# Filler matmuls in tile 0, no early projections for tile 1, and a new table of lags, in a fused Mamba-2 and ternary-FFN kernel

## The diff under test

Three things. The six first input projections of tile 1 are no longer spread into `phase2` of tile 0; they stand behind it, interleaved with the FFN of tile 0. `keep_warm` puts matmuls whose result is not used ahead of each `tr` of tile 0 (nine) and of each weight sum (one); its other counts are 0, and the entry `turn_x1` is read nowhere. The tables of lags are replaced, with many entries for single steps of tile 0 gone.

```diff
-        PLAN += phase2(0, [], mixer(1)[:EARLY], ffw[11:])
+        PLAN += phase2(0, [], [], ffw[11:])
...
-            PLAN.append(("mix", t, EARLY))
-            PLAN += interleave(mixer(t)[EARLY + 1:], ffn[:-4])
+            began = EARLY if t > 1 else 0
+            PLAN.append(("mix", t, began))
+            PLAN += interleave(mixer(t)[began + 1:], ffn[:-4])
...
         LAG = {
-            "ALL": dict(cb=4.5, cs=-1.1, dec=-6.4, decay=-1.1, down=2.7, dt_first=-0.6, ffn_last=1.1,
-                ffn_store=1.2, gate=1.7, load_uT=23.6, new_state=-2.8, res=1.6, rms_scale=0.1, scale_z=-10.3,
-                silu=-0.3, skip=-1.5, tr=4.3, turn_x1=0.5, u_scale=0.3, u_split=1.2, xdt=-0.6, xp=-0.2),
...
+            "ALL": dict(cb=4.5, decay=-1.1, down=0.5, dt_first=-0.6, dt_second=1.4, ffn_last=1.1,
+                ffn_store=0.6, gate=1.7, load_uT=23.6, new_state=-2.8, res=-2.6, rms_scale=0.1, scale_z=-10.3,
+                silu=-0.3, tr=4.3, turn_x1=0.5, u_scale=0.3, u_split=1.2, xdt=-0.2),
...
         LAG0 = {
...
+            "ALL": dict(cb=0.2, dt_first=2.4, dt_second=0.2, ffw1_abs=0.8, ffw2_abs=-1.6, ffw2_round=-0.1,
+                gate=2.5, inz=-0.5, new_state=5.7, project_1=1.3, scale_z=0.2, u_scale=0.7, xs=-0.7),
+            "PE": dict(cb=0.2, dec=-0.3, decay=-1.0, dt_first=-7.7, ffw0_round=-0.5, ffw2_abs=14.1,
+                ffw2_round=2.2, inx=16.3, new_state=-0.8, outw=0.1, tr=-0.4, y_chunk=0.4, y_state=-3.1),
...
+        WARM = {'wsum': 1, 'tr': 9, 'y_state': 0, 'new_state': 0, 'y_chunk': 0, 'turn_y': 0, 'turn_x1': 3}
...
+            def keep_warm(n, *holder):
+
+                bank = take(*holder)
+                pe.wait_ge(sem["consts"], 1)
+                for _ in range(n):
+                    mm(bank[:, 0:P], ones[:, :], ident[:, :], start=True, stop=True)
...
             def to_all(kind, n, b, given, signal):
 
+                if kind == "wsum":
+                    keep_warm(WARM["wsum"], kind, n)
...
             def tr(t, m):
                 j = turned.index(m)
                 pe.wait_ge(sem["consts"], 1)
+                if t == 0:
+                    keep_warm(WARM["tr"], "tr", t, j)
                 pe.wait_ge(sem["silu"], CT * t + m + 1)
```

More of the change, by code:

```diff
@@ L383, in build @@
         LAG = {
-            "ALL": dict(cb=4.5, cs=-1.1, dec=-6.4, decay=-1.1, down=2.7, dt_first=-0.6, ffn_last=1.1,
-                ffn_store=1.2, gate=1.7, load_uT=23.6, new_state=-2.8, res=1.6, rms_scale=0.1, scale_z=-10.3,
-                silu=-0.3, skip=-1.5, tr=4.3, turn_x1=0.5, u_scale=0.3, u_split=1.2, xdt=-0.6, xp=-0.2),
-            "PE": dict(cb=1.1, cs=0.4, dec=-7.7, decay=-1.8, down=1.1, dt_first=-4.0, ffn_last=-1.4,
-                gate=-1.3, new_state=-1.4, project=-0.7, tr=-2.1, turn_x1=0.3, turn_y=-0.7, u_scale=-1.3,
-                up=0.2, y_chunk=-4.1, y_state=-2.8),
@@ L390, in build @@
[L390 to L394, removed]
@@ L395, in build @@
-            "POOL": dict(ffn_last=2.3, new_state=0.8, rms=-3.2, skip=-0.3, xs=-8.3),
-            "SP": dict(ffn_store=-4.2, load_uT=-16.9, res=-4.6, tr=-3.4, turn_x1=-8.6),
+            "ALL": dict(cb=4.5, decay=-1.1, down=0.5, dt_first=-0.6, dt_second=1.4, ffn_last=1.1,
+                ffn_store=0.6, gate=1.7, load_uT=23.6, new_state=-2.8, res=-2.6, rms_scale=0.1, scale_z=-10.3,
+                silu=-0.3, tr=4.3, turn_x1=0.5, u_scale=0.3, u_split=1.2, xdt=-0.2),
+            "PE": dict(cb=1.1, cs=0.4, dec=-5.2, decay=-1.8, down=1.1, dt_first=-2.6, ffn_last=-1.4,
+                gate=-1.3, new_state=0.4, project=-1.3, tr=-2.1, turn_x1=6.5, turn_y=-0.1, u_scale=-1.3, up=0.2,
+                y_chunk=-4.1, y_state=-2.8),
@@ new lines, in build @@
+            "DVE": dict(cb=0.4, cs=1.5, cs_split=5.8, dec=1.3, decay=-0.5, dt_first=1.6, dt_second=6.5,
+                project=4.5, scale_z=-4.5, silu=0.4, turn_y=2.0, u_scale=1.9, u_split=0.9, up=2.6, xdt=-1.7,
+                y_chunk=-3.2, y_state=-2.1),
+            "ACT": dict(conv=3.3, cs_split=1.7, dec=0.6, decay=-0.1, dt_first=0.4, ffn_store=3.9, rms=-0.8,
+                rms_scale=3.9, tr=0.5, turn_x1=0.3, turn_y=-14.3, u_split=2.5, up=1.3, xp=2.0),
+            "POOL": dict(ffn_last=2.2, new_state=0.8, rms=-0.5, skip=0.1, xs=-7.2),
@@ L397, in build @@
+            "SP": dict(ffn_store=-4.2, load_uT=-19.5, res=-1.0, turn_x1=1.1, turn_y=-3.3),
         }
         LAG0 = {
[L399 to L419, removed]
+            "ALL": dict(cb=0.2, dt_first=2.4, dt_second=0.2, ffw1_abs=0.8, ffw2_abs=-1.6, ffw2_round=-0.1,
+                gate=2.5, inz=-0.5, new_state=5.7, project_1=1.3, scale_z=0.2, u_scale=0.7, xs=-0.7),
@@ new lines, in build @@
+            "PE": dict(cb=0.2, dec=-0.3, decay=-1.0, dt_first=-7.7, ffw0_round=-0.5, ffw2_abs=14.1,
+                ffw2_round=2.2, inx=16.3, new_state=-0.8, outw=0.1, tr=-0.4, y_chunk=0.4, y_state=-3.1),
+            "DVE": dict(conv=-1.6, decay=-2.1, dt_second=-1.1, ffw1_abs=-4.1, ffw2_abs=4.6, ffw2_round=-0.1,
+                inx=1.4, inz=0.2, new_state=-2.1, scale_z=1.3, u_scale=1.8, u_split=-0.1, xdt=-2.3,
+                y_chunk=-1.0, y_state=-1.9),
+            "ACT": dict(conv=0.1, decay=-0.7, dt_first=-2.5, ffw1_abs=0.2, tr=0.6, u_split=-3.2, xp=2.0),
@@ L420, in build @@
+            "POOL": dict(new_state=-0.5, project=0.9, skip=-4.5, xs=-2.3),
+            "SP": dict(ffn_store=1.2, ffw0_abs=-20.0, load_uT=0.7, outw=2.7, res=1.9, turn_y=3.6),
         }
+        WARM = {'wsum': 1, 'tr': 9, 'y_state': 0, 'new_state': 0, 'y_chunk': 0, 'turn_y': 0, 'turn_x1': 3}
         START, LATER = ("ffw", "inw", "outw"), ("up", "up_end", "down", "ffn_last", "ffn_store")
@@ L658, in y_state @@
                 k = NC * t + c
+                if t == 0:
+                    keep_warm(WARM["y_state"], "yo", k, 0)
                 for w, cols in enumerate(halves):
@@ L666, in new_state @@
                 k = NC * t + c
+                if t == 0:
+                    keep_warm(WARM["new_state"], "ns", k, 0)
                 for w, cols in enumerate(halves):
@@ L674, in y_chunk @@
                 k = NC * t + c
+                if t == 0 and w == 0:
+                    keep_warm(WARM["y_chunk"], "yc", k, 0)
                 pe.wait_ge(sem["xdt_done"], k + 1)
```

## The program it belongs to

```python
zxbcdt = u @ W_in.T                                  # 512 -> 2320
xBC = silu(conv4(xBC) + conv_b)                      # depthwise, 4 taps
dt = softplus(dt + dt_bias); A = -exp(A_log)
y = chunked_scan(x, dt, A, Bm, Cm) + Dp * x          # state 16 x 64 x 128
yg = y * silu(z)
y = yg * rsqrt(mean(yg * yg) + EPS) * norm_w
x1 = layernorm(u + y @ W_out.T)
wu, wg, wd = ternary_quant(W_up), ternary_quant(W_gate), ternary_quant(W_down)
out = layernorm(x1 + (silu(x1 @ wu.T) * (x1 @ wg.T)) @ wd.T)
```

## The kernel as it stood

| | |
|---|---|
| time, median of 3 | 1665.74 us (1662.85 to 1667.24) |
| profiled execution | 1662.85 us, span 1661.6 us |
| mean granted TensorE clock | 0.975 of full speed |
| TensorE busy | 1542.8 us, 93% of the span |
| VectorE busy | 1181.7 us, 71% |
| ScalarE busy | 703.4 us, 42% |
| GpSimd busy | 392.8 us, 24% |
| TensorE busy, 70 to 110 us | 9.9 of 40 us, granted clock 0.50 to 0.65 |
| TensorE busy, 400 to 500 us | 99.35 of 100 us, granted clock 1.00 |

### One profiled run, no edit

How to read it: one execution, slowest core, us unless ns; L and a number is a source line. 1 busy time by engine, 2 the same in 40 slices (tenths; PEclk the granted TensorE clock), 3 DMA queues, 4 the chain that set the end, 5 groups by cost and what they waited for, 6 DMA issues and landing times.

```text
span 1661.6 us, 21155 instructions
## 1 busy us (share of the span) xinstructions
PE 1542.8 (93%) x7820; PEld 791.7 (48%) x7820; DVE 1181.7 (71%) x2019; ACT 703.4 (42%) x1095; POOL 392.8 (24%) x415
## 2 busy tenths in 40 slices
PE   4548999999999999999999999999999999999798
PEld 1325444455545545455444555455444554445343
DVE  5867886778758687577867777586876778576345
ACT  5885553334523453324533355233533345333222
POOL 1014300253003600154002530045100540035201
PEclk9867899999999999999999999999999999999899
DMA  7124210022101220012100211012200120002200
GB/s 267 64 102 134 47 37 15 6 53 51 33 15 26 52 64 1 14 45 58 39 15 7 60 43 32 15 26 51 64 2 14 45 58 13 15 13 58 45 1 26
DMA packets 126982, 71.57 MB, mean 43 GB/s; under 512 B 108960, under 2 KB 109472, under 8 KB 125856
## 3 DMA queue, kind: packets, MB, share of 16 engines
q1 hardware_dynamic: 126880, 70.23, 16.4%
HBM read 36.26 MB, written 8.39 MB: 27 GB/s over the span
## 4 chain that ended last, share of the span: by engine, by line
PE 79%; DVE 12%; ACT 4%; issue 3%; DMA 1%; POOL 0%; SPq 0%; DVEq 0%; ACTq 0%; POOLq 0%
PE psF L701 25%; PE psM L555 17%; PE psF L710 11%; PE psM L690 7%; PE psM L679 7%; PE psM L671 3%; PE psF L690 3%; PE psM L662 2%; DVE work L922 2%; PE psM L604 2%; PE psF L653 1%; DVE sc L758 1%; DVE work L1036 1%; DVE work L991 1%; DVE work L937 1%
## 5 line engine op out<-in xcount | busy, mean ns | idle before, releaser
L701 PE MATMUL psF<-x1T,Wup 128*128 128x512 f16 x1024 | 243.6, 381 | 8.5 <-DMA x1T<-x 8.5
L701 PE MATMUL psF<-x1T,Wgate 128*128 128x512 f16 x1024 | 243.3, 381 | 0.0
L555 PE MATMUL psM<-uTs,Win 128*128 128x512 f16 x960 | 219.3, 384 | 14.8 <-DVE Win L813 7.3
L710 PE MATMUL psF<-Wdown,hid 128*128 128x512 fp8e4 x1024 | 228.9, 379 | 0.4 <-DVE hid L1078 0.4
L555 PE MATMUL psM<-Win,uTs 128*128 128x512 f16 (+1 forms) x1152 | 189.4, 312 | 10.4 <-ACT xtok L1230 10.4
L1378 POOL TENSOR_TENSOR work<-xtok,dts 128x1024 f32<-128x1024 f32 x28 | 53.3, 1905 | 602.1 <-ACT xtok L1230 602.1
L1078 DVE TENSOR_TENSOR hid<-work,hid 128x512 f16<-128x512 f32 x128 | 98.1, 766 | 133.6 <-ACT hid L1305 133.6
L922 DVE SCALAR_TENSOR_TENSOR work<-work,cw 128x512 f32<-128x512 f32 x240 | 179.9, 749 | 6.0 <-issue 0.2
L1314 ACT ACTIVATE work<-psF,wsc 128x512 f32<-128x512 f32 x128 | 88.0, 688 | 221.2 <-PE psF L701 214.1
L701 PEld LDWEIGHTS psF<-x1T,Wgate 128*128 128x128 fp8e4 x1024 | 100.0, 98 | 122.7 <-DVE work L1068 2.5
L701 PEld LDWEIGHTS psF<-x1T,Wup 128*128 128x128 fp8e4 x1024 | 100.2, 98 | 119.6 <-DMA x1T<-x 9.0
(11 more groups left out here) (191 smaller groups left out, 2186.6 us busy)
## 6 DMA issues: line engine op xcount, KB each, us to landing
uTf<-in_uT SPq DMA_DIRECT2D x8, 1024.0 KB, 6.0
res<-in_u SPq DMA_DIRECT2D x32, 256.0 KB, 3.0
out_y<-x SPq DMA_DIRECT2D x32, 256.0 KB, 2.0
hid<-in_W_inT SPq DMA_DIRECT2D x4, 512.0 KB, 8.4
work<-in_W_inT SPq DMA_DIRECT2D x1, 2048.0 KB, 9.4
hid<-in_W_upT SPq DMA_DIRECT2D x2, 1024.0 KB, 5.8
hid<-in_W_gateT SPq DMA_DIRECT2D x2, 1024.0 KB, 5.2
hid<-in_W_downT SPq DMA_DIRECT2D x2, 1024.0 KB, 6.4
```

The source lines that it names most:

```text
L555: i = mm(bank, w if channels_out else x, x if channels_out else w, start=(kd == 0 and wi == ui), stop=(kd == KD - 1 and wi == 1))
L701: ins = mm(bank[:, :], Wm[:, kd, e * P:(e + 1) * P], x1T[:, i, kd, :], start=(kd == 0 and i == 0), stop=(kd == KD - 1 and i == 1))
L710: ins = mm(bank[:, :], hid[:, i, n, c * P:(c + 1) * P], Wdown[:, h * EH + n, :], start=(n == 0 and i == 0), stop=(n == EH - 1 and i == 1))
```

## Measured

Change in run time: +2.4%.

| | before | after |
|---|---|---|
| time, median | 1664.30 us (1660.85 to 1667.24) | 1703.44 us (1698.78 to 1706.30) |
| ratio, 95% interval | | 1.0241 (1.0220 to 1.0262) |
| span of the profiled execution | 1661.6 us | 1699.2 us |
| TensorE busy | 1542.8 us | 1573.6 us |
| mean granted clock | 0.975 | 0.971 |

A forecast was written before the change was run, and what follows sets the result against it. Up to about 105 us ScalarE and VectorE bound the kernel, then TensorE. 1665.7 + 5.5 + 3.3 + 1 = 1675.5 us, less 3.5 us for the re-tuned order: 1672 us, range 1650 to 1689 us.

The forecast's parts named there:

- The re-tuned order: Whole kernel: the new lags can close part of the gaps the change opens, 3.5 us off the sum.
- The early projections: End of tile 0: without their 48 matmuls TensorE idles 5.5 us before the last output projection, 3.3 us before the FFN.
- The fillers: Tile 0's transposes: nine fillers cost 1.2 to 2.2 us, mostly in TensorE's idle gaps; net about +1 us.

## Afterwards

### Why the prediction was wrong

The main cause of the +39 us (1664.30 to 1703.44 us) is the new tables of lags, which reorder every engine's list. By themselves, on the kernel before, they cost 26.6 us (1689.42 us, ratio 1.0160). The fillers cost 3.8 to 4.7 us and the missing early projections 9.1 to 9.7 us. The three add up: 26.6 + 4.5 + 9.4 = 40.5 us, against 40.1 us (2.41%) of the whole change. Each term is a difference of ratios and uncertain by 2 to 5 us.

**The re-tuned order (the step that failed).** The prediction took 3.5 us off, since new lags could close part of the startup's gaps. Nothing in the profile said so: it was a guess, and the only term without a row. The measured term is +26.6 us instead of -3.5 us, and it decides the outcome. It has two halves. The table for the later tiles alone costs 13.8 us. There TensorE is busy 98% of the time (1282.3 of 1310 us in the kernel before, from 240 us on). The prediction used this only to say that what is lost in tile 0 is not won back, and gave the new order of these tiles no price. But where the engine that sets the time is 98% busy there is next to no slack in which a new wait could hide, in each of seven tiles. With the same new table but TensorE's old list, the kernel took 1665.01 us, no measurable difference from before (ratio 1.0010, 0.9992 to 1.0027). So it is TensorE's own order, with the round of PSUM banks that it sets, that costs the 13.8 us. In the trace, 4.3 us of it are more waits (0.4 us ahead of an up projection in every tile, 0.2 us inside a down projection that now comes too early for `hid`), and 6.8 us a lower granted clock: a gate projection that took 2.75 us took 4.44 us in four tiles. The remaining 2 us or so are not itemized. The other half, 12.8 us by the difference of the two times and uncertain by 4 to 5 us, comes with tile 0's own table: with both tables the last output projection of tile 0 starts at 223.77 us, with only that of the later tiles at 213.80 us, and before at 211.06 us. Which list does it stays open. Putting back ScalarE's lags of tile 0, or TensorE's, or those of one step that visibly held up the masks, left the time at 1690.6 to 1691.0 us, where both new tables took 1689.42 us.

**The early projections (mechanism right, two errors that nearly cancel).** The prediction said that withholding six projections of 12 matmuls removes no work but leaves TensorE idle, 5.5 us ahead of the last output projection of tile 0 and 3.3 us ahead of the first FFN matmul, 8.8 us together. With the projections put back into the whole change the kernel was 9.7 us faster; without fillers the same part was 9.1 us. The waits in the trace of the whole change are 4.36 us for the DMA transpose ahead of that output projection, not 5.5 us, and 3.33 us ahead of the first FFN matmul. What the prediction left out is the clock: behind the first wait the output projection took 7.04 us where it took 5.34 us before, 1.7 us more. The three make 9.4 us; that the predicted 8.8 us came so close is partly luck. It also counted two more projections between the last output projection and the first FFN matmul of the kernel before; its trace has four (24, 12 and 12 matmuls from 216.67, 223.06 and 226.08 us), but the 3.3 us did not rest on them.

**The fillers (mechanism right, size off).** The prediction priced nine fillers as nine of the 128x128 f32 records of the transposes, 1.2 us at the full clock, and the whole at about +1 us. But one transpose of 128x128 is one such record and a filler, a true f32 matmul of the same shape, is two: nine took 2.01 us at the full clock, and 4.21 us at the lower. The trace of the kernel before already has such a matmul, the weight sum at 65.32 us, as two records. And they do not only fill idle time. They take the PSUM bank first, so where the bank is what the transpose waits for, the fillers start when the wait is over and stand in front of it. With the fillers alone ScalarE waited 7.9 us for transposes where it had waited 0.2 us, that stage ends on ScalarE, and the kernel took 4.7 us longer. In the whole change, under the new order, ScalarE waited only 0.9 us for transposes, and the first gate projection came 2.2 us later with the fillers than without; how their 4.3 us arise there is not shown. That they would not reach the gate projection behind the next pause was right: with the fillers alone it still took 5.02 us, where a dozen takes 2.6 us at the full clock.

**The range.** 1650 to 1689 us was drawn around the two parts that could be priced and left the third a few us to either side. A retuned order of five engines over eight tiles was the part of the change with the least evidence, and should have had the widest share of the range.

The Trainium skill, page "TensorE: Matmul & The Clock Gate", section "Terms", calls the transpose mode 4 times faster for FP32. The trace does not bear out that factor here: in the kernel after, nine f32 fillers ran from 38.96 to 40.97 us, 0.22 us each, and four f32 transposes of the same shape from 40.97 to 41.40 us, 0.11 us each, which is a factor of 2.

### What to carry to other kernels

Where one engine is 98% busy, the order of its list is a term of its own: seven tiles with new waits of some 0.6 us each and a clock that falls in four of them cost 13.8 us here, with not one instruction added, and putting back that engine's list alone gave it all back. Price a filler by its own kind of instruction and look at what it waits for: one that needs the same bank as the work behind it runs after the wait, not in it. And a wait that a trace shows on the way is not yet the one that binds: taking away a 4.2 us wait of VectorE's here moved it one step on, to 5.9 us of TensorE's.

### What the runs showed of the hardware that was not expected

The granted clock fell after a wait that it survived elsewhere. In the kernel before, TensorE waits 2.22 us ahead of the last decay matmul of a chunk and the projection behind it takes 2.75 us, at a clock of 1.00. With the new order of the later tiles the same 2.22 us wait was followed by 4.44 us in four tiles and by 2.75 us in the other two. In two tiles with the very same steps around the wait, one with the fall (at 532.34 us) and one without (at 923.66 us), TensorE had been busy without a pause for the 17.78 us ahead of the wait, at a clock of 1.00. So neither the length of the wait nor the work just ahead of it told when the clock would fall to its lower level of 1.2 GHz. What does is left open. Between executions of the kernel before the mean clock varies as well: it was 0.981 in an execution of 1659.53 us and 0.973 in one of 1667.98 us. The Trainium skill, page "TensorE: Matmul & The Clock Gate", section "What's actually happening", says that the point at which the clock rises to its full level varies from run to run for one and the same kernel. The different mean clocks of the executions of the kernel before agree with such a variation; that the fall in some tiles only has the same reason is not shown.
